# A new order of the work on all four engines, 24 filling matmuls in place of 11, and another layout of two inputs in memory

**Trace summary.** The page is one execution under the profiler, slowest core; times in us unless marked ns, Lnnn a source line. Parts: engine busy times, 40 slices in busy tenths (PEclk is TensorE's granted clock), DMA queues, the critical chain, the costliest instruction groups (busy, mean ns, idle before and its releaser), DMA issues.

```text
span 148.5 us, 1830 instructions; the slowest of 8 cores (145.8 to 148.5 us)
## 1 busy us (share of the span) xinstructions
PE 111.4 (75%) x556; PEld 75.9 (51%) x556; DVE 65.5 (44%) x225; ACT 54.5 (37%) x175; POOL 50.6 (34%) x82
## 2 busy tenths in 40 slices
PE   6645999986618963499499249925689979899963
PEld 2135766644215522375377137414566848688831
DVE  1371142656172072506503497030480295985751
ACT  4022522475523833625742804305122116332220
POOL 3022250236028522420555442092330022735310
PEclk9975589999985699659959855796869999999999
DMA  5799999935000000000000000000000000011002
GB/s 75 200 256 286 363 279 342 342 147 134 8 0 2 0 4 0 2 0 0 0 0 0 4 0 0 0 0 0 0 2 0 4 0 2 0 35 35 0 0 71
DMA packets 4417, 9.64 MB, mean 65 GB/s; under 512 B 436, under 2 KB 2104, under 8 KB 4280
## 3 DMA queue, kind: packets, MB, share of 16 engines
q1 hardware_dynamic: 4408, 9.53, 21.5%
HBM read 9.00 MB, written 0.53 MB: 64 GB/s over the span
## 4 chain that ended last, share of the span: by engine, by line
PE 50%; POOL 14%; DVE 13%; issue 11%; ACT 6%; DMA 4%; SPq 1%; POOLq 0%; DVEq 0%; ACTq 0%
PE ps L708 6%; PE ps L613 5%; PE ps L453 5%; DMA wmod<-in_mod 4%; PE ps L455 4%; PE ps L454 4%; PE ps L669 3%; PE ps L787 3%; POOL probs L352 3%; PE ps L653 3%; PE ps L514 2%; POOL qrot L330 2%; ACT probs L963 2%; POOL wgu_l L321 2%; PE ps L648 1%
## 5 line engine op out<-in xcount | busy, mean ns | idle before, releaser
L453 PE MATMUL ps<-wgu_h,fh 128*128 128x512 f32 x40 | 19.3, 484 | 3.0 <-DVE wmod L1388 2.7
L455 PE MATMUL ps<-wgu_h,fl 128*128 128x512 f32 x40 | 17.7, 441 | 0.0
L454 PE MATMUL ps<-wgu_l,fh 128*128 128x512 f32 x40 | 17.6, 440 | 0.0
L321 POOL TENSOR_TENSOR wgu_l<-wgu_in,wgu_h 128x1024 fp32r<-128x1024 f32 x5 | 11.7, 2346 | 12.3 <-ACT wgu_h L993 12.3
L963 ACT ACTIVATE probs<-ps,nmax 128x130 f32<-128x130 f32 x32 | 11.4, 373 | 10.3 <-DVE nmax L1295 10.3
L1035 ACT ACTIVATE wmod<-ps 128x256 f32<-128x256 f32 x20 | 7.6, 381 | 18.4 <-PE ps L455 18.3
L352 POOL TENSOR_TENSOR probs<-probs,rinv 128x520 f32<-128x520 f32 x8 | 8.4, 1054 | 12.1 <-DVE rinv L1301 12.1
L1309 DVE COPY pT<-ps 128x512 f32<-128x512 f32 x4 | 2.8, 692 | 19.4 <-PE ps L669 19.3
L453 PEld LDWEIGHTS ps<-wgu_h,fh 128*128 128x128 f32 x40 | 8.5, 212 | 5.5 <-DVE wmod L1388 3.5
L669 PE MATMUL ps<-small,probs 128*128 128x128 f32 x32 | 6.5, 337 | 5.7 <-POOL probs L352 5.7
L1378 DVE SCALAR_TENSOR_TENSOR wmod<-wmod,ps 128x256 f32<-128x256 f32 x20 | 8.3, 416 | 5.3 <-ACT wmod L1035 4.9
(11 more groups left out here) (192 smaller groups left out, 214.9 us busy)
## 6 DMA issues: line engine op xcount, KB each, us to landing
wgu_in<-in_wgu SPq DMA_DIRECT2D x5, 512.0 KB, 17.2
wq<-in_q SPq DMA_DIRECT2D x2, 512.0 KB, 11.0
wmod<-in_mod SPq DMA_DIRECT2D x1, 1024.0 KB, 13.2
wo<-in_wo SPq DMA_DIRECT2D x2, 512.0 KB, 16.3
x<-in_x SPq DMA_DIRECT2D x2, 256.0 KB, 6.1
wmod<-in_mod SPq DMA_DIRECT2D x1, 512.0 KB, 6.5
gates<-gates_rows SPq DMA_DIRECT2D x2, 256.0 KB, 3.8
out<-x SPq DMA_DIRECT2D x4, 128.0 KB, 1.7
```

What stands on the lines that cost most here:

```text
L321: gp.tensor_tensor(wgu_l[:, k], wgu_f[:, k], wgu_h[:, k].bitcast(F32), ALU.subtract).then_inc(S["gu_lo"], 1)
L453: pe.matmul(out_, lh, rh, start=start, stop=False)
L454: pe.matmul(out_, lh, rl, start=False, stop=False)
L455: return pe.matmul(out_, ll, rh, start=False, stop=stop)
```

**Starting point.**

- time, three runs: 158.72, 149.66, 157.24 us (median 157.24)
- profiled execution: time, span of the slowest core: 150.29 us, 148.5 us
- spans of the 8 cores: 145.8 to 148.5 us
- busy: TensorE, its weight loads: 111.4 us (75%), 75.9 us
- busy: VectorE, ScalarE, GpSimd: 65.5, 54.5, 50.6 us
- chain that ended last: TensorE, GpSimd, VectorE, issue, ScalarE, DMA: 50, 14, 13, 11, 6, 4%
- waits of TensorE in the opening: 2.1 us on the load of the modulation weights, 2.3 us on the normalised rows
- granted TensorE clock, 20 to 30, 80 to 90, 110 to 148.5 us: 1.00, 0.73, 0.97
- loads: first eight stretches of 3.7 us: 75 to 363 GB/s; 9.64 MB in all

**Task.**

```python
mod = (silu(c) @ wmod).reshape(16, 6, 1, -1)          # sa, ca, ga, sb, cb, gb
ga, gb = (sign(g) * max(|g|, 0.25) for g in (ga, gb))
h = layernorm(x) * (1 + ca) + sa
x = x + ga * attention(h)
h = layernorm(x) * (1 + cb) + sb
x = x + gb * ffn(h)

# attention: 16 query heads on 4 key/value heads, 64 features each (32 plain, 32 with rotary positions),
#   T = 256; the first 128 positions of k and v are pooled to 2 blocks of 64, the last 128 stay as they are,
#   so there are 130 keys; a causal mask by key position; softmax; probs @ v; @ Wo
# ffn: router softmax over 128 experts, top 4; 8 basis functions silu(gate) * up of 128 each, mixed by
#   amplitudes of the chosen experts, @ w_down; plus one shared silu(gate) * up @ shared_w_down of 256
```

**Modification.** The loads are issued in the same order. x and the query weights are laid out on the host so that each partition reads one run of memory in each load (before, two runs of 1 KB for x and two of 2 KB for the query weights). The 11 filling matmuls at the start become 16, with 8 more between `modulation_attention_T` and `project_k`, and they write bank A2 in place of FR + 1. The lists of TensorE, ScalarE, VectorE and GpSimd have the same functions in a new order. The diff, with the last parts of ScalarE's and VectorE's lists left out:

```diff
--- before.py
+++ after.py
@@ -232,16 +232,15 @@
             def load(name, dst, src):
                 sp.dma_start(dst, src).then_inc(LD[name], 16)
 
-            x_tiles = x_in.rearrange("b (u p) d -> u p b d", p=P)
             load("small", small[:], small_in)
-            load("xl", x[:, 1:NT:2, :], x_tiles[1])
+            load("xl", x[:, 1:NT:2, :], x_in[1])
             load("mod0", wmod0[:], mod0_in)
-            load("xf", x[:, 0:NT:2, :], x_tiles[0])
+            load("xf", x[:, 0:NT:2, :], x_in[0])
             load("k", wk[:], wk_in)
             load("tab", tab[:], tab_in)
             load("v", wv[:], wv_in)
             for t in range(2):
-                load(f"q{t}", wq[:, :, 512 * t:512 * t + 512], q_in[:, :, 512 * t:512 * t + 512])
+                load(f"q{t}", wq[:, :, 512 * t:512 * t + 512], q_in[t])
             load("tab2", tab2[:], tab2_in)
             load("mod1", wmod1[:], mod1_in)
             load("gu0", wgu_f[:, 0], wgu_in[:, 0])
@@ -396,53 +395,53 @@
             constants_in_place()
             inverse_std(0)
             inverse_std(1)
-            row_127()
             turned_keys(0)
             value_rows(0)
+            value_rows(1)
+            row_127()
             turned_keys(1)
-            value_rows(1)
-            few_columns()
             turned_queries(0, 0)
             turned_queries(0, 1)
+            few_columns()
             even_rows()
-            low_gu(0)
-            turned_queries(1, 0)
-            turned_queries(1, 1)
             rows_127()
             normalise(0)
+            turned_queries(1, 0)
             normalise(1)
-            low_gu(1)
+            turned_queries(1, 1)
             normalise(2)
             ln2(0)
+            normalise(3)
+            low_gu(0)
+            f_low(0)
             ln2(1)
-            f_low(0)
-            normalise(3)
+            low_gu(1)
+            normalise(4)
             low_gu(2)
-            f_low(1)
             low_gu(3)
-            normalise(4)
             low_gu(4)
             normalise(5)
+            ln2(2)
+            f_low(1)
             normalise(6)
             normalise(7)
-            gated_down()
             mix_sum(0, 2)
-            ln2(2)
-            f_low(2)
             mix_sum(0, 3)
             mix_sum(0, 4)
             ln2(3)
+            f_low(2)
             f_low(3)
             mix_sum(1, 2)
             mix_sum(1, 3)
             mix_sum(1, 4)
-            add_ffn(0)
             mix_sum(2, 2)
             mix_sum(2, 3)
             mix_sum(2, 4)
+            mix_sum(3, 2)
+            add_ffn(0)
             add_ffn(1)
-            mix_sum(3, 2)
             mix_sum(3, 3)
+            gated_down()
             add_ffn(2)
 
         @block.tensor
@@ -457,7 +456,7 @@
             def keep_busy(n):
                 pe.wait_ge(S["zero_done"], 1)
                 for _ in range(n):
-                    pe.matmul(ps[:, FR + 1, :], zero16[:, 0:P], zero16[:, 0:512], start=True, stop=True)
+                    pe.matmul(ps[:, A2, :], zero16[:, 0:P], zero16[:, 0:512], start=True, stop=True)
 
             def modulation_attention():
 
@@ -788,108 +787,113 @@
                 if hi == 3:
                     ins.then_inc(S["d_out_ps"], 1)
 
-            keep_busy(11)
+            keep_busy(4)
+            keep_busy(4)
+            keep_busy(4)
+            keep_busy(4)
             modulation_attention()
-            modulation_attention_T()
             to_features(0)
             to_features(1)
+            modulation_attention_T()
+            keep_busy(4)
+            keep_busy(4)
+            project_k(0)
+            project_k(1)
             means(0)
             means(1)
-            project_k(0)
-            project_k(1)
             project_q(0, 0)
+            keys_T(0)
             pool_k()
-            keys_T(0)
-            project_v(0)
-            project_v(1)
             keys_T(1)
             project_q(0, 1)
             pool_turned()
+            query_127()
+            turn_back()
+            queries_T(0, 0)
+            query_127_T()
+            modulation_late()
+            queries_T(0, 1)
+            scores(0)
+            project_v(0)
+            project_v(1)
+            modulation_late_T()
+            score_difference()
+            scores(1)
             few_values()
-            modulation_late()
-            queries_T(0, 0)
-            turn_back()
-            query_127()
-            modulation_late_T()
-            queries_T(0, 1)
             project_q(1, 0)
-            scores(0)
-            query_127_T()
-            scores(1)
+            scores(2)
             project_q(1, 1)
-            scores(2)
-            score_difference()
+            first_rows()
+            scores(3)
+            probs_T(0)
+            spread_rows()
+            late_probs(0, 0)
+            probs_T(1)
             queries_T(1, 0)
             queries_T(1, 1)
-            probs_T(0)
-            first_rows()
-            scores(3)
-            probs_T(1)
-            spread_rows()
-            late_probs(0, 0)
+            scores(4)
+            probs_T(2)
             values(0, 0)
-            probs_T(2)
-            scores(4)
+            probs_T(3)
             f_features(0)
+            late_probs(0, 1)
             f_logits(0)
-            f_chunk(0, 0)
-            probs_T(3)
-            late_probs(0, 1)
-            f_chunk(0, 1)
-            f_coefT(0)
             values(0, 1)
             scores(5)
-            f_weights(0)
-            f_features(1)
+            f_chunk(0, 0)
+            f_coefT(0)
             project_out(0, 0)
             project_out(0, 1)
+            f_weights(0)
             scores(6)
+            f_features(1)
+            f_chunk(0, 1)
+            f_logits(1)
+            f_chunk(0, 2)
             probs_T(4)
-            f_chunk(0, 2)
-            f_logits(1)
+            scores(7)
+            f_chunk(0, 3)
+            f_chunk(0, 4)
+            f_coefT(1)
             probs_T(5)
-            scores(7)
             late_probs(1, 0)
-            f_chunk(0, 3)
+            f_chunk(1, 0)
+            f_features(2)
             values(1, 0)
-            f_coefT(1)
             probs_T(6)
-            f_chunk(0, 4)
+            f_chunk(1, 1)
+            late_probs(1, 1)
+            probs_T(7)
+            f_logits(2)
             f_weights(1)
-            f_features(2)
-            f_chunk(1, 0)
-            f_logits(2)
-            probs_T(7)
-            late_probs(1, 1)
-            f_chunk(1, 1)
             project_out(1, 0)
-            values(1, 1)
             f_inner_T(0)
             f_coefT(2)
+            values(1, 1)
+            f_weights(2)
             f_chunk(1, 2)
             project_out(1, 1)
-            f_weights(2)
-            f_down(0)
             f_chunk(1, 3)
             f_chunk(1, 4)
+            f_down(0)
             f_features(3)
             f_chunk(2, 0)
             f_logits(3)
             f_chunk(2, 1)
             f_chunk(2, 2)
-            f_inner_T(1)
+            f_chunk(2, 3)
             f_coefT(3)
-            f_chunk(2, 3)
             f_chunk(2, 4)
-            f_weights(3)
-            f_down(1)
             f_chunk(3, 1)
             f_chunk(3, 2)
+            f_weights(3)
+            f_inner_T(1)
+            f_chunk(3, 3)
+            f_down(1)
+            f_chunk(3, 4)
             f_inner_T(2)
-            f_chunk(3, 3)
-            f_chunk(3, 4)
+            f_chunk(3, 0)
             f_down(2)
-            f_chunk(3, 0)
             f_inner_T(3, 0, 1)
             f_inner_T(3, 1, 3)
             f_down(3, 0, 1)
@@ -1045,69 +1049,69 @@
             modulation_rows()
             hidden(0)
             hidden(1)
+            keys_in_rows(0)
+            keys_in_rows(1)
             hidden_means(0)
             hidden_means(1)
-            keys_in_rows(0)
-            keys_in_rows(1)
-            queries_in_rows(0, 0)
             keys_out(0)
             keys_out(1)
+            queries_in_rows(0, 0)
             queries_in_rows(0, 1)
+            rows_of_127()
+            queries_out(0, 0)
+            queries_out(0, 1)
+            late_modulation_rows()
+            exps(0)
             values_out()
-            late_modulation_rows()
-            queries_out(0, 0)
-            rows_of_127()
-            queries_out(0, 1)
             high_gu(0)
-            exps(0)
-            queries_in_rows(1, 0)
-            queries_in_rows(1, 1)
+            exps_127()
             exps(1)
             high_gu(1)
-            exps_127()
+            queries_in_rows(1, 0)
+            exps(2)
+            queries_in_rows(1, 1)
+            rows_out()
+            probs_out(0)
+            exps(3)
             queries_out(1, 0)
-            probs_out(0)
-            exps(2)
             queries_out(1, 1)
-            rows_out()
-            exps(3)
+            probs_out(2)
             f_scaled(0)
             attended(0, 0)
             f_hidden(0)
```

(126 more changed lines are left out.)

**After the run.** The edit saved 28.6% of the run time.

The changed kernel took 106.48, 117.85, 108.17 and 107.00 us, median 107.59 us; the kernel before, four times, 158.72, 149.66, 157.24 and 149.21 us, median 153.45 us. The ratio is 0.714 (95% interval 0.706 to 0.723), so the time fell by 29%. In some executions of either kernel, and in two of the experiments, one die or some cores are held at a lower clock: the ratios leave such executions out, and where an experiment's profile shows it only the other cores are read.

The account below looks back on a forecast made before the run. The prediction took the kernel, where the change acts, as bound by TensorE and the short chains it waits for. Sum: 150.3 - 3.5 - 1.5 - 2.0 - 1.0 + 1.0 (new waits) = 143.3 us; predicted 143.5 us, range 138.5 to 149.5 us.

Parts of the forecast that it names:

- The opening: Up to the first scores: more fillers and a held-up clock give 3.5 us, projections moved behind the first scores 1.5 us.
- clock and shorter waits: Opening: means, project_k and project_q lose about 3.5 us, 1 us of wait goes; limited by query weights, 3.5 us counted.
- moved projections: project_v (1.89 us) and a project_q (1.7 us) go behind the first scores; work returns later in gaps, 1.5 us kept.
- The two long waits of the middle: Third f_features waits 4.4 us, 2 us to be kept; probs_T(4) waits 4.6 us behind a low_gu, about 1 us expected.
- a danger: Clock falls again in gaps as at 80 to 100 us (0.73), giving the opening's gain back twice; near 154 us.
- The tail from 110 us: From 110 us to the end: 33.2 us of TensorE work in 38.5 us, said to keep its length.
- The rival: Ahead of normalise(5): three low_gu (7 us) starve the probability chain, clock falls, near 154 us; slower by over 2%: 0.08.

**Why the prediction was wrong.**

The prediction was 143.5 us, with a range of 138.5 to 149.5 us; the kernel took 107.6 us. Its direction was right, and its size was off by a factor of six (7.0 us against 43 us).

**The main cause of the outcome** is the new order of the four lists behind the first score round. With 11 filling matmuls, the old layout and the old sequence up to the first score round, and the new order behind it (which holds the projections that the change moves there), the kernel took 112.2 us, 37.6 us less than the kernel before. With the whole new opening and the old order behind it, it took 145.4 us. In steps, each kernel with the 24 filling matmuls and the new layout, against about 149.8 us for the kernel before, which has neither:

| new order reaches to | time | step |
|---|---|---|
| nowhere (before) | 149.8 us | |
| scores(0) | 145.4 us | 4.4 us |
| scores(4) | 137.7 us | 7.7 us |
| scores(7) | 122.6 us | 15.1 us |
| the end (after) | 106.5 us | 16.1 us |

**How an order costs 38 us.** No engine has less work after the change. Before it, each engine stood at an item of its list and waited for another engine, while work that was ready stood behind that item. One such ring of before, in its chain of waits (start, duration, what):

```profile
79.57 0.65 PE ps L653 x8
80.22 0.60 PE ps L669 x4
...
81.33 1.52 ACT probs L963 x8
82.84 0.94 ACT wgu_h L993
...
83.85 2.34 POOL wgu_l L321
86.19 1.02 POOL probs L352
...
87.26 1.13 PE ps L669 x4
```

Read from the end: TensorE waited 4.6 us, until 87.26 us, for round 5 to be normalised. GpSimd did that at 86.19 us, because low_gu(4) stood ahead of it. That needed high_gu(4), which stood behind exps(6) on ScalarE, and exps(6) needed scores(6) of TensorE. So round 5 waited for round 6, for no reason of the data: its sums were ready 12 us before, as VectorE's row says:

```profile
73.89 0.18 DVE L1301 RECIPROCAL rinv<-psums 128x4 f32<-128x4 f32 x1 [0.24 <-ACT probs L963]
```

After, high_gu(4) stands ahead of exps(6), and normalise(5) still comes 6.7 us behind its sums, with three low_gu in between (7.3 us, to 58.25 us). TensorE does not feel it, since it has scores(7) and two chunks in its list first:

```profile
50.93 7.32 POOL L320 TENSOR_TENSOR wgu_l<-wgu_in,wgu_h 128x1024 fp32r<-128x1024 f32 x3
58.22 1.04 POOL L351 TENSOR_TENSOR probs<-probs,rinv 128x520 f32<-128x520 f32 x1
...
57.38 0.38 PE L647 MATMUL ps<-mask,id 128*128 128x260 bf16 x2
...
58.34 0.50 PE L452 MATMUL ps<-wgu_h,fh 128*128 128x512 f32 x1
...
61.36 0.60 PE L668 MATMUL ps<-small,probs 128*128 128x128 f32 x4
```

The other long wait, 4.4 us of the third f_features, is of the same kind:

```profile
95.87 0.17 DVE L1325 TENSOR_TENSOR oT<-oT,fix 128x8 f32<-128x8 f32 x1 [3.78 <-ACT oT L977]
...
96.21 1.05 POOL L352 TENSOR_TENSOR probs<-probs,rinv 128x520 f32<-128x520 f32 x1 [5.16 <-DVE rinv L1301]
...
99.79 0.22 POOL L358 TENSOR_SCALAR veps<-mv 128x1 f32<-128x1 f32 x1
...
101.78 0.69 PE L722 MATMUL ps<-small,xh 128*128 128x128 f32 x2 [4.42 <-ACT xh L999]
```

f_features(2) needs ln2(2) of GpSimd, whose input was ready at 88.3 us but which stood behind normalise(7) until 99.8 us. GpSimd waited 5.2 us for the sums of round 7, and these stood on VectorE behind late_rows(1, 0), which waited for values(1, 0) of TensorE, though the exponentials were done at 92.3 us. After, ln2(2) stands ahead of normalise(6), and the sums of round 7 ahead of late_rows(1, 0). The shorter waits were not followed back one by one, and how the gain divides among the four lists was not run.

**The clock follows the waits.** Before, the wait of round 5 is followed by a stretch at the lower level (windows of the slowest core; the clock is the third number from the end):

```profile
82.70:87.20 4.50, 0.00 (x0) 0.00 (x0) 3.12 (x7) 2.01 (x7) 3.35 (x2) 0.71 0.00 0
87.20:95.50 8.30, 8.24 (x36) 5.01 (x37) 4.35 (x16) 1.83 (x9) 1.06 (x2) 0.54 0.00 0
```

TensorE did nothing for 4.5 us and then worked for 8.2 us at 0.54, little over the lower level of 1.2 GHz. Over the kernel the same work took 106.5 us before and 87.4 us after, without the filling matmuls. The Trainium skill (TensorE: Matmul & The Clock Gate, section "HAM oscillation — how this bites in real kernels") describes a kernel whose waits for loads put the clock back to half again and again; this trace agrees, with waits on other engines in place of loads. But the clock follows and is not the cause. When the waits of the old order were filled with 85 further matmuls on zeros, the clock stood at 0.976 and the cores still took 140 to 141 us, against 143 to 146 us with the same opening without them; 18 of them, put ahead of the wrong function, cost another 2.3 us. So in the old order the clock is worth about 6 us (an estimate: the median of 144.4 us without the fillers, less 141.0, plus 2.3). It counts in full only once the waits are gone and TensorE is busy for 92% of the span.

Point by point:

- **The opening (5.0 us predicted: 3.5 us for clock and shorter waits, which the filling matmuls were to bring, and 1.5 us for moved projections).** The sum was right against the old order: with the whole new opening and the old order behind it the kernel gained 4.4 us, and with only the 24 filling matmuls and the new layout in the old order about 3 us. In the trace of the former the first score round starts 9.8 us earlier and the third f_features 5.1 us earlier, so about half returns as moved work, as was said. With the new order behind it the same opening in the old sequence, projections moved, costs 5.7 us (112.2 against 106.5 us), more than the 3.5 us. The filling matmuls are a small part of that: with 11 in place of 24 in the new order the kernel was 1.3 us slower, which is within the noise.
- **The two long waits of the middle (3.0 us predicted).** Both waits were there to be won, and three moves on GpSimd that aim at just these two gained 4.5 us. One of them was misnamed: the wait of 4.6 us is that of probs_T(5), not of probs_T(4).
- **Here the step failed: the middle was taken as these two waits, 9 us, of which a third would be kept.** TensorE was idle for 37.1 us before. The two waits of the opening and these two are 13.4 us of it; the other 24 us are waits of 3.2 us and less at many places. I priced what I could name and let the rest stand. The new order took away 28.3 us of idle time, and with the new order behind the opening alone the kernel gained 37.6 us.
- **The clock was priced in the opening only.** The clock of 0.66 to 0.83 between 60 and 110 us was in the windows that I had read, and I took it as given, or as a danger. It hung on the waits, and went with them: of the 19.1 us of TensorE time saved only the opening's share was in the sum.
- **The tail from 110 us was to keep its length.** Half right. The last 25 us, from f_features(3) on, are the same (25.2 and 25.1 us). But f_features(3) came at 123.3 us, not at 110. From scores(7) to f_features(2) it was 13.6 us and is 6.3 us, and from there to f_features(3) 21.5 us and is 15.6 us. With the new order only as far as scores(7) the kernel took 122.6 us, so 16 us are won in what I had called the end of the middle and the tail.
- **The rival (three low_gu in a row starve the chain of the probabilities, 154 us).** The three do stand in a row and normalise(5) does come 6.7 us behind its sums, but TensorE does not wait for it. A late result costs only if the list of its reader has nothing else in front of it.
- **Layout.** It was not run by itself. Together with 13 more filling matmuls it gave about 3 us in the old order, and the loads of the query weights landed 8.8 us after issue in place of 11.0 us; how much of the opening's gain is the layout stays open. It is no more than a part of the 4.4 to 5.7 us.

**What to carry to other kernels.**

When TensorE is busy for 75% of a kernel of fixed lists and the other engines for 35 to 45%, price a reordering by all of the idle time (here 37 us), and by the floor that TensorE's work sets at the full clock, not by the two longest waits. The trace before has this floor: TensorE's busy time in stretches of 4 us, each times its granted clock, adds up to 94.0 us, some 89 us without the filling matmuls. This is an estimate; the kernel after has 87.4 us of its own work in a span of 104 us. Reaching the floor is not certain, so it is an end of the range and not its middle.

Here single moves gave half of what they removed, because the next wait stood behind (9 us removed, 4.5 us gained), and the gain came when all lists were changed together. So look for rings in which a round waits for a later one.

**What the runs showed of the hardware that was not expected.**

A tiny copy on VectorE can take as long as an instruction of GpSimd beside it. Before the change, taking four numbers out of eight:

```profile
67.97 0.16 DVE L1354 COPY take<-top 128x4 f32<-128x4 f32 x1
...
83.85 2.34 POOL L321 TENSOR_TENSOR wgu_l<-wgu_in,wgu_h 128x1024 fp32r<-128x1024 f32 x1 [3.80 <-ACT wgu_h L993]
...
84.38 1.84 DVE L1354 COPY take<-top 128x4 f32<-128x4 f32 x1
```

The same copy takes 0.16 us alone and 1.84 us beside low_gu, and ends at 86.22 us, within 0.03 us of low_gu's end at 86.19 us. After the change the same happens to an addition of 128 x 8:

```profile
46.02 2.38 POOL L320 TENSOR_TENSOR wgu_l<-wgu_in,wgu_h 128x1024 fp32r<-128x1024 f32 x1
...
46.31 2.11 DVE L1329 TENSOR_TENSOR oT<-oT,fix 128x8 f32<-128x8 f32 x1
...
48.35 0.28 DVE L1364 SCALAR_TENSOR_TENSOR coef<-rest,ex 128x128 f32<-128x128 f32 x1
```

It ends within 0.02 us of low_gu. The Trainium skill (SBUF — State Buffer, section "SBUF: two separate sides") says that VectorE and GpSimd share a pair of ports, and that for some instructions of VectorE, among them those with two inputs in SBUF beside an instruction of GpSimd that reads SBUF, whichever engine starts first holds the pair for its whole instruction while the other blocks; the trace agrees. This can reach TensorE: the coefficients behind that addition, ready at 48.6 us, are what it waits 0.9 us for, the second longest of its waits after the change. Five low_gu of 2.3 to 2.5 us each are the places to look.
